# First image of a spectral block: input tiles loaded ahead of most constants, filter weights mixed between row copies, sums of the fold on VectorE

### What does this kernel compute?

```python
# spectral block, on x (4, 128, 128, 128) = (image, h, w, channel)
f = fftshift(fft2(x)); amp = abs(f); phase = angle(f)
gate_h = sigmoid(einsum('bhwc,cd->bhwd', amp, w_h) + b_h)
gate_l = sigmoid(einsum('bhwc,cd->bhwd', amp, w_l) + b_l)
mod_amp = amp * gate_h + amp * gate_l
spatial = real(ifft2(ifftshift(mod_amp * exp(i * phase))))
conv = conv3x3(spatial, w_f) + b_f
y = swish(conv) + x
z = layernorm(y, eps=1e-3) * gamma + beta
# sequence block, on z as 512 sequences of 128 positions: layernorm, Mamba2
# (in_proj, conv of 4 taps, silu, scan, gate, RMS norm, out_proj), linear,
# residual, then layernorm and a GELU MLP with residual
```

### Which lines change?

It acts on the beginning alone, before the loop over the images.

- SyncE loads the two DFT matrices (on a semaphore of their own), then the first two input tiles, then the other constants and the filter, then the other six tiles. Before, all tiles came behind all constants.
- TensorE starts the row transforms once the DFT matrices are there and the tile is folded; it waits for the other constants and for the weights after the eight row tiles. Before, it waited for both ahead of the first one.
- The sums of the first image's fold move from GpSimd to VectorE (`sums_of`), each one tile ahead of VectorE's row copies; GpSimd keeps the differences. `folded` now counts tiles and the new `odd_made` counts differences. The folds of the later images stay on GpSimd.
- VectorE's mixing of the filter stands between its row copies (after copies 1, 2, 3 and 6), ScalarE's `wf_hi` after its copy 4; ScalarE waits for `wf_ready` before it writes amplitudes over the filter's staging area, which moves from `rowspec`'s place to the amplitudes'.

```diff
--- before.py
+++ after.py
@@ -109,7 +109,7 @@
         over = Place(nc, "f_", row_at)
         s_hi = over("s_hi", [P, RING + 2, SPAN], FR)
         s_lo = over("s_lo", [P, RING + 2, SPAN], FR)
-        over = Place(nc, "f_", row_at)
+        over = Place(nc, "f_", amp_at)
         wf_raw = over("wf_raw", [P, 3, 3, C])
         wf_full = over("wf_full", [P, POS, 3, C])
         wf_even = over("wf_even", [P, 2, 3, C])
@@ -128,7 +128,7 @@
         wf_mixed, wf_hi_ready, wf_ready, mhalf_ready = (
             sem("f_" + n) for n in ("wf_mixed", "wf_hi_ready", "wf_ready", "mhalf_ready"))
         x_in, y_mm, y_free = sems("f_x_in", 8), sems("f_y_mm", 4), sems("f_y_free", 4)
-        folded = sem("f_folded")
+        dft_in, odd_made, folded = sem("f_dft_in"), sem("f_odd_made"), sem("f_folded")
         f_mm, sq_ready, spec_ready, ss_ready, amp_ready = (
             sem("f_" + n) for n in ("f_mm", "sq_ready", "spec_ready", "ss_ready", "amp_ready"))
         ampT_mm, ampT_ready, gate_mm, sig_ready, gsum_ready, gT_mm, gated, edge_scaled = (
@@ -147,7 +147,7 @@
 
         GROUPS = HALF // 4
         G17 = GROUPS + 1
-        NCONST = 16 * 14
+        NCONST = 16 * 12
 
         def clear_counts():
             for one in counted:
@@ -161,7 +161,16 @@
         def _(sp):
             for one in z_out:
                 sp.sem_inc(one)
-            for t, src in ((dft_h, a["dft_h"]), (dft_o, a["dft_o"]), (fold_re, a["fold_re"]), (fold_im, a["fold_im"]),
+            def x_tile(b, t):
+
+                src = a["x_cols"][ds(sp.snap(b * 8 + t), 1)].rearrange("o h n -> (o h) n")
+                sp.dma_start(xt[:, t].rearrange("p k n -> p (k n)"), src).then_inc(x_in[t], 16)
+
+            for t, src in ((dft_h, a["dft_h"]), (dft_o, a["dft_o"])):
+                sp.dma_start(t[:, :], src).then_inc(dft_in, 16)
+            for t in TILE_ORDER[:2]:
+                x_tile(0, t)
+            for t, src in ((fold_re, a["fold_re"]), (fold_im, a["fold_im"]),
                            (ident, a["ident"]), (wh, a["w_h"]), (wl, a["w_l"]), (idft_h, a["idft_h"])):
                 sp.dma_start(t[:, :], src).then_inc(consts_in, 16)
             sp.dma_start(half_w[:, :, :].rearrange("p n w -> p (n w)"), a["half_w"]).then_inc(consts_in, 16)
@@ -170,10 +179,8 @@
             sp.dma_start(gamma[:, :], a["gamma"].partition_broadcast(P)).then_inc(consts_in, 16)
             sp.dma_start(beta[:, :], a["beta"].partition_broadcast(P)).then_inc(consts_in, 16)
             sp.dma_start(wf_raw[:, :, :, :], a["w_f"].rearrange("(k x) c d -> c k x d", k=3)).then_inc(wf_in, 16)
-            def x_tile(b, t):
-
-                src = a["x_cols"][ds(sp.snap(b * 8 + t), 1)].rearrange("o h n -> (o h) n")
-                sp.dma_start(xt[:, t].rearrange("p k n -> p (k n)"), src).then_inc(x_in[t], 16)
+            for t in TILE_ORDER[2:]:
+                x_tile(0, t)
 
             def image(b, last):
                 done = sp.snap(b * 32 + 32)
@@ -208,8 +215,6 @@
                         xres_load(n + 4, n % 4)
                     if n >= 2:
                         z_store(n - 2, (n - 2) % 4)
-            for t in TILE_ORDER:
-                x_tile(0, t)
             with sp.Fori(0, IMAGES - 1) as b:
                 image(b, False)
             image(IMAGES - 1, True)
@@ -271,14 +276,13 @@
                     if n < 4 and 4 * k + 5 + n < UNITS:
                         columns(b, 4 * k + 5 + n)
 
-            pe.wait_ge(consts_in, NCONST)
-            pe.wait_ge(wf_ready, 1)
+            pe.wait_ge(dft_in, 32)
             for one in y_mm:
                 pe.sem_inc(one)
             def row_tile(b, n):
 
                 t = TILE_ORDER[n]
-                pe.wait_ge(folded, b * 16 + (2 * n + 2))
+                pe.wait_ge(folded, b * 8 + (n + 1))
                 odd = first_odd if n == 0 else xt[:, TILE_ORDER[n - 1], 1, :]
                 for j in range(4):
                     pe.wait_ge(y_free[j], b * 8 + (n + 1))
@@ -378,15 +382,14 @@
 
             for n in range(8):
                 row_tile(0, n)
+            pe.wait_ge(consts_in, NCONST)
+            pe.wait_ge(wf_ready, 1)
             with pe.Fori(0, IMAGES - 1) as b:
                 image(b, False)
             image(IMAGES - 1, True)
 
         @block.scalar
         def _(act):
-            act.wait_ge(consts_in, NCONST)
-            act.wait_ge(wf_mixed, 11)
-            act.activation(wf_hi[:, :, :, :], wf_full[:, :, :, :], ACT.Copy).then_inc(wf_hi_ready, 1)
             for one in (y_free[0], y_free[2]):
                 act.sem_inc(one)
             def row_copy(b, t):
@@ -418,6 +421,7 @@
                         act.activation(edge_amp[:, :, :], work[:, 7, 0:256].rearrange("p (r c) -> p r c", r=2),
                                        ACT.Sqrt).then_inc(amp_ready, 1)
                     if g == 1:
+                        act.wait_ge(wf_ready, 1)
                         for j in range(4):
                             act.wait_ge(z_out[j], b * 128 + 1)
                         act.sem_inc(waited)
@@ -507,6 +511,10 @@
             act.preload_act_table(ACT.Sqrt)
             for t in range(8):
                 row_copy(0, t)
+                if t == 4:
+                    act.wait_ge(consts_in, NCONST)
+                    act.wait_ge(wf_mixed, 11)
+                    act.activation(wf_hi[:, :, :, :], wf_full[:, :, :, :], ACT.Copy).then_inc(wf_hi_ready, 1)
             with act.Fori(0, IMAGES - 1) as b:
                 image(b, False)
             image(IMAGES - 1, True)
@@ -570,23 +578,6 @@
                     ins = dve.bn_aggr(mv[:, k % 2, 4 * h + r, :], stats[:, k % 2, 4 * h + r, :])
                 ins.then_inc(mv_ready, 1)
 
-            dve.wait_ge(consts_in, NCONST)
-            dve.wait_ge(wf_in, 16)
-            dve.scalar_tensor_tensor(out=wf_even[:, 0], in0=wf_raw[:, 2], scalar=0.25, in1=wf_raw[:, 0],
-                                     op0=ALU.mult, op1=ALU.add).then_inc(wf_mixed, 1)
-            dve.tensor_tensor(wf_even[:, 1], wf_raw[:, 2], wf_raw[:, 0], ALU.add).then_inc(wf_mixed, 1)
-            dve.tensor_scalar(wf_full[:, 0], wf_raw[:, 0], 4.0, None, ALU.mult).then_inc(wf_mixed, 1)
-            dve.tensor_copy(wf_full[:, 5], wf_raw[:, 2])
-            dve.wait_ge(wf_mixed, 3)
-            for p, part, odd in ((1, 0, 0.5), (2, 0, -0.5), (3, 1, 1.0), (4, 1, -1.0)):
-                dve.scalar_tensor_tensor(out=wf_full[:, p], in0=wf_raw[:, 1], scalar=odd, in1=wf_even[:, part],
-                                         op0=ALU.mult, op1=ALU.add).then_inc(wf_mixed, 1)
-            dve.wait_ge(wf_mixed, 7)
-            for p, scale in ((1, -8.0 / 3.0), (2, -8.0 / 3.0), (3, 2.0 / 3.0), (4, 2.0 / 3.0)):
-                dve.tensor_scalar(wf_full[:, p], wf_full[:, p], scale, None, ALU.mult).then_inc(wf_mixed, 1)
-            dve.wait_ge(wf_hi_ready, 1)
-            dve.tensor_tensor(wf_lo[:, :, :, :], wf_full[:, :, :, :], wf_hi[:, :, :, :].bitcast(FP),
-                              ALU.subtract).then_inc(wf_ready, 1)
             for one in (y_free[1], y_free[3], ysum_done, *y_done):
                 dve.sem_inc(one)
             def row_copy(b, t):
@@ -666,8 +657,38 @@
                     for t in range(4, 8):
                         row_copy(b + 1, t)
 
+            def sums_of(n):
+                t = TILE_ORDER[n]
+                near, far = xt[:, t, 0, :], xt[:, t, 1, :]
+                dve.wait_ge(odd_made, n + 1)
+                dve.tensor_tensor(near, near, far, ALU.add).then_inc(folded, 1)
+
+            sums_of(0)
             for t in range(8):
+                if t + 1 < 8:
+                    sums_of(t + 1)
                 row_copy(0, t)
+                if t == 1:
+                    dve.wait_ge(consts_in, NCONST)
+                    dve.wait_ge(wf_in, 16)
+                    dve.scalar_tensor_tensor(out=wf_even[:, 0], in0=wf_raw[:, 2], scalar=0.25, in1=wf_raw[:, 0],
+                                             op0=ALU.mult, op1=ALU.add).then_inc(wf_mixed, 1)
+                    dve.tensor_tensor(wf_even[:, 1], wf_raw[:, 2], wf_raw[:, 0], ALU.add).then_inc(wf_mixed, 1)
+                    dve.tensor_scalar(wf_full[:, 0], wf_raw[:, 0], 4.0, None, ALU.mult).then_inc(wf_mixed, 1)
+                    dve.tensor_copy(wf_full[:, 5], wf_raw[:, 2])
+                if t == 2:
+                    dve.wait_ge(wf_mixed, 3)
+                    for p, part, odd in ((1, 0, 0.5), (2, 0, -0.5), (3, 1, 1.0), (4, 1, -1.0)):
+                        dve.scalar_tensor_tensor(out=wf_full[:, p], in0=wf_raw[:, 1], scalar=odd, in1=wf_even[:, part],
+                                                 op0=ALU.mult, op1=ALU.add).then_inc(wf_mixed, 1)
+                if t == 3:
+                    dve.wait_ge(wf_mixed, 7)
+                    for p, scale in ((1, -8.0 / 3.0), (2, -8.0 / 3.0), (3, 2.0 / 3.0), (4, 2.0 / 3.0)):
+                        dve.tensor_scalar(wf_full[:, p], wf_full[:, p], scale, None, ALU.mult).then_inc(wf_mixed, 1)
+                if t == 6:
```

(22 more changed lines are left out.)

### What does the profiler show before the change?

One profiled execution on the slowest core, in us unless ns is written; L12 is line 12 of the kernel. 1 busy time (PEld: TensorE's weight loads), 2 busy tenths in 40 slices (PEclk: granted clock), 3 DMA queues, 4 the chain that ended last, 5 costly groups with the idle time before them and its releaser, 6 DMA issues. The chain is left out here.

```text
span 3993.6 us, 94687 instructions
## 1 busy us (share of the span) xinstructions
PE 3684.2 (92%) x32455; PEld 2736.1 (69%) x32455; DVE 3553.6 (89%) x8904; ACT 3154.0 (79%) x4936; POOL 2745.5 (69%) x2777
## 2 busy tenths in 40 slices
PE   6988898888898939999999999999999999999998
PEld 4788588668858826666666666666666666666665
DVE  6888778787877838999999999999999999999997
ACT  5446635644573538999999999999999999999997
POOL 4068128506811647888888888888888888888886
PEclk9999999999999969999999999999999999999999
DMA  2033013103300221111111111111111111111110
GB/s 99 22 113 112 12 66 132 60 12 116 118 11 31 93 68 36 40 41 43 42 39 39 39 45 41 40 39 39 41 43 42 39 39 39 45 41 40 39 39 27
DMA packets 202731, 206.18 MB, mean 52 GB/s; under 512 B 14384, under 2 KB 149296, under 8 KB 198448
## 3 DMA queue, kind: packets, MB, share of 16 engines
q1 hardware_dynamic: 202544, 203.70, 15.4%
HBM read 136.55 MB, written 67.11 MB: 51 GB/s over the span
## 5 line engine op out<-in xcount | busy, mean ns | idle before, releaser
L1444 DVE TENSOR_TENSOR g_mmat<-g_emat,g_ps 128x1024 f32<-128x1024 f32 x512 | 622.5, 1216 | 2.6 <-PE g_ps L1101 2.6
L1284 ACT ACTIVATE g_emat<-g_ps 128x1024 f32<-128x1024 f32 x512 | 496.5, 1021 | 90.0 <-PE g_ps L1129 88.6
L1387 DVE SCALAR_TENSOR_TENSOR g_acc<-g_ps,g_conv_w,g_acc 128x504 f32<-128x504 f32 (+1 forms) x768 | 561.3, 731 | 1.1 <-ACT g_tap L1252 1.0
L970 POOL TENSOR_TENSOR g_acc<-g_acc,g_tap 128x508 f32<-128x508 f32 x384 | 488.8, 1273 | 17.1 <-DVE g_acc L1387 4.7
L1126 PE MATMUL g_ps<-g_rz,g_l 128*128 128x512 f32 x1024 | 393.8, 465 | 0.0
L241 PE MATMUL f_ps<-f_s_hi,f_wf_hi 128*128 128x256 f32 x1152 | 362.6, 315 | 4.9 <-DVE f_s_lo L526 4.9
L458 ACT ACTIVATE f_s_hi<-f_ps 128x384 fp32r<-128x384 f32 x256 | 125.8, 491 | 278.7 <-PE f_ps L229 273.8
L698 POOL MEMSET f_s_hi<- 128x192 f32 x4 | 1.0, 258 | 475.8 <-PE f_ps L361 475.8
L242 PE MATMUL f_ps<-f_s_lo,f_wf_hi 128*128 128x256 f32 x1152 | 328.2, 285 | 0.0
L243 PE MATMUL f_ps<-f_s_hi,f_wf_lo 128*128 128x256 f32 x1152 | 327.8, 285 | 0.0
L1129 PE MATMUL g_ps<-g_mask_b,g_ident_b 128*128 128x512 bf16 x1024 | 311.2, 386 | 0.0
(11 more groups left out here) (194 smaller groups left out, 12314.0 us busy)
## 6 DMA issues: line engine op xcount, KB each, us to landing
f_xt<-in_x_cols SPq DMA_DIRECT2D x32, 1024.0 KB, 4.9
f_xres<-in_x SPq DMA_DIRECT2D x128, 256.0 KB, 2.9
z<-f_zout SPq DMA_DIRECT2D x128, 256.0 KB, 2.0
g_zin<-z SPq DMA_DIRECT2D x128, 256.0 KB, 2.8
g_zres<-z SPq DMA_DIRECT2D x128, 256.0 KB, 2.9
out<-g_outb SPq DMA_DIRECT2D x128, 256.0 KB, 2.0
f_wf_raw<-in_w_f SPq DMA_DIRECT2D x1, 576.0 KB, 6.7
g_wx<-in_in_proj_t SPq DMA_DIRECT2D x1, 192.0 KB, 2.5
```

Source lines behind the costliest of these rows:

```text
L970: pool.tensor_tensor(acc[:, j, :, 1:], acc[:, j, :, 1:], tap1[:, j, :, 0:P - 1], ALU.add).then_inc(add_p[j], 1)
L1284: act.activation(emat[:, g, :].rearrange("p (b n) -> p b n", b=2), ps[:, D_BANK[g]:D_BANK[g] + 2, :], ACT.Exp).then_inc(e_a[g], 1)
L1387: dve.scalar_tensor_tensor(out=acc[:, j, :, k:], in0=four(ps[:, bank, :])[:, :, 0:P - k], scalar=conv_w[:, j, 3 - k:4 - k], in1=acc[:, j, ...
L1444: dve.tensor_tensor(mmat[:, g, :].rearrange("p (h n) -> p h n", h=HEADS), emat[:, g, :].rearrange("p (h n) -> p h n", h=HEADS), ps[:, CB, ...
```

### How fast was the old version?

| what | value |
|---|---|
| time, median of 3 runs | 3996.38 us (3992.8 to 3997.46) |
| time of the profiled execution | 3995.37 us |
| its span in the trace | 3993.6 us |
| mean granted TensorE clock | 0.979 |
| PE / DVE / ACT / POOL busy | 92% / 89% / 79% / 69% |
| PE busy, 0 to 20 us, 20 to 40 us, 40 to 60 us | 0.00, 6.79, 20.00 us |
| POOL busy in the same stretches | 3.31, 19.11, 18.83 us |
| DVE busy in the same stretches | 5.52, 11.12, 11.97 us |

### What was expected?

The beginning was taken as bound by one chain, TensorE idle until 33.22 us. First sum at 12 us, last sum near 44.5, plus 7.9 gives 52.4 against 64.4: 12 us gained, 3984 us, 8 in 10 between 3979 and 3990.

### Did it help?

About level: a run takes 0.27% less time than it did.

The changed kernel took 3984.88 us (median of 9, 3981.99 to 3986.42) against 3995.39 us for the kernel before (median of 9, 3992.8 to 3998.06). The ratio is 0.9973 with a 95% interval of 0.9963 to 0.9983: about 10.5 us less, 7 to 15 by the interval. The prediction was 3984 us in 3979 to 3990.

What follows compares the result with a forecast made beforehand.

Steps and rivals of the forecast that it cites:

- The end of the row transforms: Last row copy of the first image: predicted at 52.4 us instead of 64.4, all 12 us reaching the kernel's end.
- The start: Kernel's beginning: first tile landed at 7.5 us, difference 3.1, sum about 1.5, so TensorE starts near 12 us.
- The turns: First image's row tiles: 4 turns of 3.9 us and 3 with mixing of 5.6, last sum near 44.5 us.
- A missed wait: First image's fold: from the first sum at 12 us the forecast counted only turns, with no wait for later tiles.
- tail: After the last sum: two copies, the low part (3.6 us) and the last two copies, 7.9 us in all.
- The reserve of 5 us: Filter mixing on VectorE: four scalings counted under 0.6 us each; at 1.9 again beside GpSimd, some 5 us go.
- two other prices: First image's fold and filter mixing: 3.1 us for the first difference and 3.6 for the low part.
- The rival: Row transforms: matmuls stay at 0.45 us, up to 7 us a tile, ending at 68 to 69; 4000 us; slower 0.02.
- a term of 1.5 us in a turn: First image's fold: each tile's sum on VectorE takes about 1.5 us, added to GpSimd's difference of 2.4.

### Why was the prediction right, and which of its terms were off?

The main cause of the 10.5 us is that the first image's row transforms end 12.4 us sooner: the last row copy ends at 52.00 us instead of 64.41, and everything behind it is shifted. They end sooner because TensorE no longer waits for the filter and the constants (first matmul at 11.10 us instead of 33.22), because the first tiles are loaded first, and because GpSimd and VectorE share each tile's fold. With parts of it put back the last row copy ended at 56.9 us (the load order), 60.7 us (the sums) and 70.8 us (both). The prediction had said 52.4 us and a gain of 12. The traces confirm the shift up to the next image's first squares (11.2 us sooner) and the last image's (11.6 us).

Point by point:

- The end of the row transforms. The prediction let everything gained there reach the end; of 12.4 us at the last copy 10.5 did.
- The start. The prediction put the first tile's landing at 7.5 us and TensorE's first matmul near 12. The tile landed at 6.6 and the matmul began at 11.10. The first difference took 2.34 us, not the 3.1 of before.
- The turns. A tile's turn was predicted as GpSimd's difference plus VectorE's sum, 3.9 us, and 5.6 us where part of the filter's mixing stands in it. Measured from sum to sum: 3.8 us without mixing, and 5.1, 5.5 and 4.7 us with it. The sum took 1.22 us instead of the assumed 1.5.
- A missed wait. The prediction let no tile be waited for once the first was there. GpSimd stood idle 6.1 us for the third tile, which had been put behind the constants and the filter; 4.7 of these came on top of a plain turn. With three tiles ahead of the constants, and GpSimd's wait moved to the fourth tile (3.65 us), the squares of the edge rows, the first work behind the row transforms, started 3.1 us sooner. This miss was covered by an earlier start (1.0 us), shorter turns (2.1) and a shorter tail (6.0 us from the last sum, not 7.9). These errors happen to cancel: that the last copy came within 0.4 us of the predicted time is luck.
- The reserve of 5 us. The prediction feared that the four scalings of the filter would again take 1.9 us each beside GpSimd. They took 0.51 on average, 1.02 at most: in the changed kernel GpSimd has only one operation per tile and idles at least 1.4 us between two. The prediction named this risk for the scalings alone, but took two other prices from the same kind of overlap: 3.1 us for the first difference, which takes 2.34 with VectorE idle, and 3.6 for the low part of the filter, which takes 2.55 with GpSimd idle.
- The rival, by which TensorE's matmuls would stay at the pace of the first ones through its new gaps. They did not: they went from 0.42 to 0.27 us after 3.5 us of work and stayed there through gaps of up to 3.1 us. The granted clock fell only behind the row transforms, to 0.57 on average from 52 to 56 us, and the first group's squares came 10.8 us sooner where the edge squares had come 11.9.

What the prediction had not seen is how much the parts of the change need each other. It counted the sums on VectorE only as a term of 1.5 us in a turn. With the sums alone put back on GpSimd the last row copy ended at 60.7 us and the kernel took 0.9997 of the time before (0.9988 to 1.0007): 8.7 us of the 12.4 at the copies were gone, and the time shows no gain. Two things come together there. A turn takes 4.96 us for GpSimd's two operations (measured with the mixing out of the way) instead of 3.77 for difference and sum on two engines. And GpSimd then has an operation of about 2.4 us running nearly all the time, behind which VectorE's operations with their inputs in SBUF must wait: eight of the twelve small ones of the mixing (384 elements) took 2.5 to 2.7 us instead of 0.35 to 0.55, the mixing 25.8 us instead of 9.4. With the sums on GpSimd and all mixing behind the row copies these ended at 54.1 us, and the same mixing took 7.5 us. So the mixing beside a busy GpSimd held the copies back by 6.6 us. How the 8.7 us divide between the longer turns and the dearer mixing the runs do not show, because the changed kernel pays for mixing between its copies too, an estimated 5.0 us from its longer turns and its tail.

The Trainium skill, page "SBUF — State Buffer", section "Who interferes with whom", states that VectorE shares one pair of SBUF ports with GpSimd: an instruction of VectorE with two inputs in SBUF and one of GpSimd that reads SBUF exclude each other, as does a copy or scaling of VectorE in its two-port mode, and the one that issues second is blocked until the first ends. The traces agree: beside a busy GpSimd most additions and scalings of SBUF tiles took 2.5 to 2.7 us, while row copies out of PSUM took 1.0 to 1.1 us in every run. The kernel before shows both directions. Its low part waited for an operation of GpSimd that ended at 30.10 us and took 3.58 us instead of 2.55, and the next operation of GpSimd then took 4.54 us instead of 2.35:

```profile
28.93 3.58 DVE L588 TENSOR_TENSOR f_wf_lo<-f_wf_full,f_wf_hi 128x2304 fp32r<-128x2304 f32 x1 [3.53 <-ACT f_wf_hi L389]
30.18 4.54 POOL L689 TENSOR_TENSOR f_xt<-f_xt 128x1024 f32<-128x1024 f32 x1
```

With both the sums and the load order put back, so that only the mixing was moved and TensorE no longer waited for it, the kernel was 6.2 us slower than before, although TensorE started 11 us sooner. With the load order alone put back the last row copy ended at 56.9 instead of 52.0 us: the order is worth 4.9 us there.

What stays open: how much of a gain at the row copies reaches the end. With the tiles behind the constants 7.5 us at the row copies became 1.8 us in the time, and the trace shows 3.6 us of it lost within the first image at a mean granted clock of 0.96 instead of 0.98. With the low part behind the copies 10.7 us at the edge squares became 4.2 us. With three tiles first 15.0 us there became 11.5. The changed kernel itself lost 1.1 us between the edge squares and the first group's, where its clock was low. That a new start time of the stages meets the clock's changes differently fits these traces. The runs do not show it as the cause of all the difference, nor that it would be the same in every execution.

### What carries over to other kernels?

Before work is put into gaps of VectorE, look at what GpSimd does in that stretch: beside back-to-back operations of GpSimd eight of twelve small SBUF operations cost a whole one of theirs, so that filling a gap can cost more than the wait that it removes. When an engine is released early, follow the chain that takes over, link by link, up to the loads: here the early start of TensorE without the other two parts made the kernel slower, with either of the two put back the time showed no gain (0.9997 and 0.9994), and the next wait was for the third tile. A shift of some 10 us at the start of a kernel is to be read at landmarks of the trace, as differences of some microseconds arise in the later stages (3.6 us within the first image in one trace, at a lower mean clock).

### What was not expected of the hardware?

- With the sums on GpSimd, VectorE and GpSimd mostly took turns in the mixing, and nearly all of the price fell on VectorE: eight of twelve operations of 0.35 to 0.55 us became 2.5 to 2.7 us, while GpSimd's went from 2.35 to at most 2.56 us.
- A gap of 2.55 us on TensorE was followed by a granted clock of 0.57 on average over 4 us in the changed kernel, a gap of 2.56 us at the same place by 1.00 in the kernel with three tiles first. With the low clock two matmuls of the fold along w took 2.07 us, without it 1.12. The length of the gap alone does not tell whether the clock falls. The Trainium skill, page "TensorE: Matmul & The Clock Gate", section "What's actually happening", says that the chip's observation runs freely and does not restart with the kernel. Two equal gaps with different ends fit that; no run here tests it.
